# Centre x, turn it, and multiply rstd in later, as a row

## The chip, the cores and the metric

The kernel runs on all 8 cores of one Trainium2 chip. Each core takes 512 of the 4096 tokens (two batches of 2048) and computes their whole output; it reads all 2048 tokens of its batch, since attention needs them. No core waits for another. The metric is device time in microseconds (us) of the slowest core. Engines are called TensorE (PE in the profile, its weight loads PEld), VectorE (DVE), ScalarE (ACT), GpSimd (POOL) and SyncE (SP), which only starts transfers.

## The reference, cut to what matters

```python
xn = (x - mean(x)) / sqrt(var(x) + 1e-5)             # layer norm over 512
q, k = xn @ Wq.T, xn @ Wk.T                          # rank 64
scores = q @ k.T                                     # the same for all 16 heads
attn = softmax(scores)                               # (ones over heads)
s = (attn @ (xn @ Wv.T)) @ Wo.T
ffn = (silu(xn @ w_gate.T) * (xn @ w_up.T)) @ w_down.T    # hidden 2048
out = x + s * silu(ffn)
```

All heads have the same scores, so `attn @ xn @ (Wv.T @ Wo.T)` is all of the attention's output; the product of Wv and Wo is called the fold. All is float32, and precision is kept by splitting: an operand becomes a high part (rounded to float32r) and a rest, and a product becomes three (high x high, high x rest, rest x high). A product of two unsplit float32 operands is one matmul in the program and two instructions in the trace.

## The kernel before, in words

Tiles are 128 partitions by 512 columns. The order of work on every engine is written by hand: each engine has its own program, semaphores join them, and each takes its instructions strictly in order. A table (`put`, L61 to L88) hangs small pieces of work beside the stages of the 16 chunks of the feed-forward part.

*The start.* SyncE queues the loads (L275 to L291): fold chunks 0, 1, 2 (each 512 KB, one quarter of Wv and Wo; Wv's part of chunk 0 goes through ScalarE's queue), the core's own x in four tiles of 256 KB, fold chunk 3, then gate and up weights of chunk 0 (`gu(0)`), `wqk`, `down(0)`, `gu(1)`, the next tokens x(1), the transposed other tokens `xr`, and so on. TensorE computes the fold in four banks: chunk 0 to 2 as split products (`fold_first` L357, `fold_part` L371), for which ScalarE and VectorE make high parts and rests, chunk 3 as whole float32 products (`fold_whole_part` L350). VectorE takes the statistics of own x (L728, L876), ScalarE the square root (L656), VectorE one Newton step (`own_deviation` L742) and the normalisation of the four tiles (`normalize` L752). TensorE turns the tiles (`turn` L383, 16 transposes) between the first three and the last column block of fold chunk 3; ScalarE and VectorE copy the turned x out as high part and rest (`xt_own`, L578 and L759). The first gate product (`first_gate` L439) starts as soon as the first of these is there.

*The feed-forward chunks.* For chunk c TensorE runs gate(c) (12 products into bank 4; chunk 0 uses bank 0), up(c) (12 into bank 5) and down(c-1) (12). ScalarE takes silu out of the gate's bank, VectorE multiplies it with the up bank (`gated`), ScalarE and VectorE split the result. The weights of the next chunk are split meanwhile (`split_gu`, `split_down`). One gate product waits until the silu before it has read the bank (L459).

*Beside them:* `sum_wk` and `centre_wk` take the column mean out of Wk (so keys of raw tokens are keys of centred tokens) and split `wqk`; `own` makes the core's own queries and first keys; `keys` 1 to 3 come from the raw transposed tokens `xr`, which `split_x` splits; `scores` are 16 tiles of 128 keys by 512 queries, whose missing rstd is multiplied on while ScalarE copies them out (L617; own keys have it, L613); `guess` and GpSimd's `other_deviations` (L327) make the rstd of the 12 other token tiles; `norm` normalises those tiles; `find_max` and `shift` prepare the softmax; `exp`, `split_p` and `split_xn` prepare the first tiles of the attention.

*The end.* TensorE multiplies the softmax numerators with xn (`attend` L519), then with the fold, which went to DRAM and back, and VectorE writes x + s * g.

Of the kernel before, what the change touches and what calls it, by code (L numbers as in the profile page):

```python
# [18 lines left out]
F32 = mybir.dt.float32  # L19
# [7 lines left out]
P = 128  # L27
# [18 lines left out]
WARM_UP = 8  # L46
GATE, UP, DOWN, REST = range(4)
# [6 lines left out]
def put(stage, indices, *places):  # L54
# [6 lines left out]
put("stats", range(TT, TILES), (0, GATE), (0, DOWN), (2, UP), (2, DOWN), (3, DOWN), (4, GATE))  # L61
put("load_x", [3], (2, UP))
put("split_x", range(KD), (0, DOWN), (1, GATE))
put("own", [0], (1, UP))
put("split_x", range(KD, KD + 2), (1, DOWN))
put("split_x", range(2 * KD, 3 * KD), (3, GATE), (3, UP))
put("sum_wk", [0], (0, UP))
put("centre_wk", [0], (0, DOWN))
put("store_fold", range(1, KD), (0, DOWN), (1, GATE))
put("guess", [1], (4, UP))  # L70
put("keys", [1], (2, GATE))
put("keys_split", [1], (2, UP))
put("split_x", range(KD + 2, 2 * KD), (2, GATE))
put("keys", [2], (3, GATE))
put("keys_split", [2], (3, UP))
put("keys", [3], (4, GATE))
put("keys_split", [3], (4, UP))
put("scores", range(TILES), (5, GATE), (5, UP), (5, DOWN), (6, GATE), (6, UP), (6, DOWN), (7, GATE), (7, UP))
put("find_max", [0], (7, REST))
put("shift", range(TILES), (8, UP), (9, GATE), (9, UP), (10, GATE), (11, GATE), (12, GATE), (13, GATE), (14, GATE))  # L80
put("norm", range(TT, TILES), (4, DOWN), (6, DOWN), (7, UP), (8, UP), (8, DOWN), (9, DOWN), (10, DOWN), (12, UP),
    (13, DOWN), (14, UP), (14, DOWN), (15, GATE))
EXP_AT = 11
# [4 lines left out]
put("split_xn", range(XN_BESIDE), *[(c, GATE) for c in range(8, HC)])  # L88


def build_program():
# [14 lines left out]
    with ExitStack() as ctx:  # L106
# [54 lines left out]
        p_sum = sb("p_sum", [P, N], F32, after_scores)  # L161
        after_scores.close()
# [8 lines left out]
        run_max = sb("run_max", [P, N], F32)  # L171
# [8 lines left out]
        turned = sb("turned", [P, N], F32)  # L180
        max_row = sb("max_row", [P, N], F32)
        rinv = sb("rinv", [P, TT], F32)
# [12 lines left out]
        GATE_BANK = [0] + [B_GATE] * (HC - 1)  # L195
# [6 lines left out]
        wv_last_loaded = [sem(f"wv_last_loaded{i}") for i in range(2)]  # L202
# [55 lines left out]
        def _(sp):  # L258
# [18 lines left out]
            for j in range(1, KD - 1):  # L277
                load_wvo(j)
# [62 lines left out]
        def _(pe):  # L341
# [158 lines left out]
            for n in range(2):  # L500
                for i in range(3):
                    fold_first(n, i)
# [480 lines left out]
```

## Time and profile before

| | us |
|---|---|
| median of 3 runs (lowest, highest) | 228.12 (228.06, 228.39) |
| the profiled execution's own time | 228.1 |
| its span on the slowest core (core 2); fastest | 226.6; 225.2 |
| TensorE busy | 220.1 (97%) |
| VectorE busy | 159.4 (70%) |
| ScalarE busy | 113.9 (50%) |
| GpSimd busy | 4.3 (2%) |

The span runs from the first to the last instruction of one core; the run's time has 1.5 us more. A busy share is an average over stages with different limits. TensorE's matmuls are pipelined, so a product's own duration (0.39 us for 512 columns of split operands) is longer than the distance to the next one.

### The profile page before, as it was taken

The numbers are of one execution on the slowest core, as the hardware profiler recorded it, in microseconds if no ns is written. First come the engines' busy times: TensorE is split into PE (matmuls) and PEld (weight loads), VectorE is DVE, ScalarE is ACT, GpSimd is POOL, SyncE is SP. The second block draws the span as 40 slices with busy tenths as digits, with TensorE's granted clock in tenths as the row PEclk, the third lists the DMA queues.
The fourth block names the chain that finished last, engine by engine and source line by source line (L and its number), as shares of the span: only waits on it lengthen the run. The fifth ranks groups of instructions, "written<-read, shape, count | busy, mean of one in ns | idle before, by whom it ended". The sixth has DMA issues, their size and how long they took to land.

```text
span 226.6 us, 3437 instructions; the slowest of 8 cores (225.2 to 226.6 us)
## 1 busy us (share of the span) xinstructions
PE 220.1 (97%) x986; PEld 181.9 (80%) x986; DVE 159.4 (70%) x297; ACT 113.9 (50%) x199; POOL 4.3 (2%) x20
## 2 busy tenths in 40 slices
PE   7699999999999999999999999999999999999994
PEld 7576888888888888888888888888888888888883
DVE  2485997986995957588986674988620899962255
ACT  4205887554664556563344288474316999302200
POOL 1000000000005000000000000000000000000000
PEclk9969999999999999999999999999999999999999
DMA  6999987795214030504404412422103900000013
GB/s 145 257 311 306 344 234 307 197 250 204 77 64 137 5 139 1 142 0 140 136 15 130 139 33 108 142 85 57 46 0 97 276 0 1 0 3 0 0 46 139
DMA packets 10193, 26.69 MB, mean 118 GB/s; under 512 B 960, under 2 KB 1984, under 8 KB 9536
## 3 DMA queue, kind: packets, MB, share of 16 engines
q1 hardware_dynamic: 9744, 25.17, 35.7%
q10 hardware_dynamic: 432, 1.31, 1.8%
q8 instruction: 8, 0.13, 0.2%
q14 instruction: 9, 0.07, 0.1%
HBM read 24.38 MB, written 2.10 MB: 117 GB/s over the span
## 4 chain that ended last, share of the span: by engine, by line
PE 94%; DMA 3%; DVE 0%; SPq 0%; ACT 0%; issue 0%; DVEq 0%; ACTq 0%
PE ps L347 43%; PE ps L475 19%; PE ps L521 19%; PE ps L380 3%; PE ps L426 3%; DMA fold_whole<-wvo 3%; PE ps L407 2%; PE ps L354 2%; PE ps L442 1%; PE ps L387 1%; SPq L276 0%; ACT fold_hi L568 0%; DVE g L945 0%; DVE x_res L948 0%; PE ps L395 0%
## 5 line engine op out<-in xcount | busy, mean ns | idle before, releaser
L475 PE MATMUL ps<-xt_own,gu_hi 128*128 128x512 f32 x128 | 39.5, 390 | 0.0
L347 PE MATMUL ps<-xt_own,gu_hi 128*128 128x512 f32 x120 | 36.9, 389 | 0.0
L707 DVE TENSOR_TENSOR gu_lo<-gu_whole,gu_hi 128x512 fp32r<-128x512 f32 x32 | 21.9, 687 | 13.1 <-ACT gu_hi L568 13.1
L475 PEld LDWEIGHTS ps<-xt_own,gu_hi 128*128 128x128 f32 x128 | 23.9, 188 | 5.0 <-issue 0.2
L568 ACT ACTIVATE gu_hi<-gu_whole 128x512 fp32r<-128x512 f32 x32 | 19.1, 624 | 14.9 <-DMA gu_whole<-wgu 14.9
L347 PEld LDWEIGHTS ps<-xt_own,gu_hi 128*128 128x128 f32 x120 | 22.5, 188 | 4.7
L475 PE MATMUL ps<-xt_own,gu_lo 128*128 128x512 f32 x64 | 24.9, 389 | 0.0
L347 PE MATMUL ps<-down_hi,gated_hi 128*128 128x512 f32 x64 | 24.9, 389 | 0.0
L347 PE MATMUL ps<-down_lo,gated_hi 128*128 128x512 f32 x64 | 24.9, 389 | 0.0
L347 PE MATMUL ps<-down_hi,gated_lo 128*128 128x512 f32 x64 | 24.9, 389 | 0.0
L521 PE MATMUL ps<-p_hi,xn_hi 128*128 128x512 f32 x64 | 24.9, 389 | 0.0
L521 PE MATMUL ps<-p_lo,xn_hi 128*128 128x512 f32 x64 | 24.9, 389 | 0.0
L521 PE MATMUL ps<-p_hi,xn_lo 128*128 128x512 f32 x64 | 24.9, 389 | 0.0
L347 PE MATMUL ps<-xt_own,gu_lo 128*128 128x512 f32 x60 | 23.4, 389 | 0.0
L568 ACT ACTIVATE gated_hi<-gated_whole 128x512 fp32r<-128x512 f32 x16 | 10.1, 631 | 17.2 <-DVE gated_whole L918 15.5
L860 DVE TENSOR_TENSOR p_sum<-p_sum,p_whole 128x512 f32<-128x512 f32 x15 | 10.3, 685 | 9.9 <-ACT p_whole L622 9.9
L672 ACT ACTIVATE silu<-ps 128x512 f32<-128x512 f32 x16 | 9.6, 598 | 10.1 <-PE ps L347 9.9
L475 PEld LDWEIGHTS ps<-xt_own,gu_lo 128*128 128x128 f32 x64 | 12.0, 188 | 2.5
L347 PEld LDWEIGHTS ps<-down_lo,gated_hi 128*128 128x128 f32 x64 | 12.0, 188 | 2.5
L521 PEld LDWEIGHTS ps<-p_lo,xn_hi 128*128 128x128 f32 x64 | 12.0, 188 | 2.5
L347 PEld LDWEIGHTS ps<-down_hi,gated_lo 128*128 128x128 f32 x64 | 12.0, 188 | 2.5
L521 PEld LDWEIGHTS ps<-p_hi,xn_lo 128*128 128x128 f32 x64 | 12.0, 188 | 2.5
(127 smaller groups left out, 375.4 us busy)
## 6 DMA issues: line engine op xcount, KB each, us to landing
gu_whole<-wgu SPq DMA_DIRECT2D x16, 512.0 KB, 4.9
down_whole<-wdown SPq DMA_DIRECT2D x16, 256.0 KB, 3.3
xn_whole<-x SPq DMA_DIRECT2D x3, 1024.0 KB, 11.2
xr_whole<-xt SPq DMA_DIRECT2D x2, 1024.0 KB, 17.4
fold_whole<-wvo SPq DMA_DIRECT2D x2, 512.0 KB, 7.5
xn_whole<-x SPq DMA_DIRECT2D x4, 256.0 KB, 9.2
fold_scratch<-fold_out SPq DMA_DIRECT2D x1, 1024.0 KB, 6.2
xr_whole<-xt ACTq DMA_DIRECT2D x1, 1024.0 KB, 8.1
```

Of the source, the lines that this page charges most:

```text
L347: ins = mm(dst, stat(a), mov(b), start=(first and i == 0), stop=(last and i == 2))
L354: mm(ps[:, k, :], fold_whole[:, KD - 1, WV, k * P:(k + 1) * P], fold_whole[:, KD - 1, WO, :], start=False, stop=True).then_inc(fold_done, 1)
L380: mm(ps[:, k, :], fold[a][:, j, WV, k * P:(k + 1) * P], fold[b][:, j, WO, :], start=False, stop=False)
L387: one = nc.tensor.transpose(ps[:, TURN_BANKS[k], t * P:(t + 1) * P], xn_whole[:, t, k * P:(k + 1) * P], ident[:])
L407: last = mm(ps[:, B_SIDE, :], wkk[:, k, :], (xr_hi, xr_lo)[b][n % 2][:, k, :], start=(k == 0 and b == HI), stop=(k == KD - 1 and b == LO))
L426: last = mm(ps[:, B_SIDE + j % 2, :], keys[:, j * P:(j + 1) * P], qs[:, h, :], start=(h == HI), stop=(h == LO))
L475: last = mm(ps[:, B_UP, :], (gu_hi, gu_lo)[a][c % 2][:, 1, k, :], xt_own[:, b, k, :], start=(k == 0 and i == 0), stop=(k == KD - 1 and i = ...
L521: last = mm(ps[:, B_AX + k, :], xn[a][:, j, k * P:(k + 1) * P], p[b][:, j, :], start=(j == 0 and i == 0), stop=(j == TILES - 1 and i == 2))
L568: return nc.scalar.activation(dst, src, ACT.Copy)
L672: nc.scalar.activation(silu[:, c % 2, :], ps[:, GATE_BANK[c], :], ACT.Silu).then_inc(silu_done, 1)
L707: return nc.vector.tensor_tensor(dst, whole, first.bitcast(F32), ALU.subtract)
L860: nc.vector.tensor_tensor(p_sum[:], p_sum[:], p_whole[:, j, :], ALU.add).then_inc(summed, 1)
```

## The change

1. Own x is only centred before it is turned; its rstd is left out of `xt_own`. Tiles 0 and 1 are centred by GpSimd, tiles 2 and 3 by VectorE, each as soon as its mean is known.
2. rstd of own tokens is made by VectorE (a reciprocal) and GpSimd (one Newton step), laid out by GpSimd and spread by a VectorE transpose into a row over tokens (`rstd_row`). It is multiplied onto each gate product (a new VectorE instruction per chunk, ahead of silu), onto the own queries, onto the own scores (as for other tokens) and, at the end, onto the down product inside silu. The up product keeps no rstd; the last silu supplies it.
3. In the attention, x is centred while it is split, and rstd goes onto the softmax numerators while they are split; the 16 normalisations fall away.
4. All four fold chunks are loaded ahead of own x. Chunks 0 and 1 are whole float32 products, chunks 2 and 3 split ones; the rest of chunk 3's Wo is made by GpSimd. gu(0) is loaded in two halves.
5. The small work beside the chunks is laid out anew, mostly about one chunk later, and up(0) goes to bank 1.

```diff
+CENTRED_BY_POOL = 2
+HIGH_FIRST = (9, 11, 12, 13, 14,)
+LOW_FIRST = (9, 11, 13, 14,)
...
+put("stats", range(TT, TILES), (0, DOWN), (1, REST), (2, UP), (3, UP), (4, GATE), (4, REST))
+put("own_split", [0], (1, REST))
+put("load_x", [3], (3, GATE))
+put("store_fold", range(2, KD), (0, GATE))
+put("sum_wk", [0], (1, GATE))
+put("split_x", range(KD), (0, REST), (0, REST))
+put("centre_wk", [0], (1, UP))
+put("own", [0], (1, DOWN))
+put("keys", [1], (2, DOWN))
+put("keys_split", [1], (3, GATE))
+put("split_x", range(KD, 2 * KD), (2, REST), (3, GATE))
+put("keys", [2], (3, DOWN))
+put("keys_split", [2], (4, UP))
+put("split_x", range(2 * KD, 3 * KD), (4, DOWN), (4, REST))
+put("keys", [3], (5, UP))
+put("keys_split", [3], (5, UP))
+put("guess", [1], (5, DOWN))
+put("scores", range(TILES), (6, UP), (6, DOWN), (7, GATE), (7, UP), (7, DOWN), (8, GATE), (8, UP), (8, DOWN))
+put("find_max", [0], (8, REST))
+put("shift", range(TILES), (9, UP), (9, REST), (10, UP), (10, DOWN), (11, UP), (12, UP), (13, UP), (14, UP))
+EXP_AT = 12
+put("split_xn", range(XN_BESIDE), (7, GATE), (8, GATE), (9, GATE), (10, GATE), (10, DOWN), (11, GATE), (12, REST), (14, DOWN))
...
-            for j in range(1, KD - 1):
+            for j in range(1, KD):
                 load_wvo(j)
             for t in range(TT):
                 sp.dma_start(xn_whole[:, t, :], x[t]).then_inc(x_loaded[t], 16)
-            sp.dma_start(fold_whole[:, KD - 1, WO], wvo[KD - 1, :, WO]).then_inc(wvo_loaded[KD - 1], 16)
-            for i, half in enumerate(HALVES):
-                sp.dma_start(fold_whole[:, KD - 1, WV, half], wvo[KD - 1, :, WV, half]).then_inc(wv_last_loaded[i], 16)
-            load_gu(0)
+            for part in (GATE, UP):
+                sp.dma_start(gu_whole[0][:, part], wgu[0, :, part]).then_inc(gu_first_loaded[part], 16)
...
+            def last_wo_rest():
+                pool.wait_ge(wo_hi_ready, 2)
+                nc.gpsimd.tensor_tensor(fold_lo[:, KD - 1, WO], fold_whole[:, KD - 1, WO],
+                                        fold_hi[:, KD - 1, WO].bitcast(F32), ALU.subtract).then_inc(last_wo_lo, 1)
+
+            def centre(t):
+                pool.wait_ge(aggr_ready, t + 1)
+                nc.gpsimd.tensor_tensor(xn_whole[:, t, :], xn_whole[:, t, :], mv[:, t, 0:1].broadcast_to([P, DIM]),
+                                        ALU.subtract).then_inc(centred_pool, 1)
+
+            def own_deviation():
+
+                v, w, r = mv[:, 0:TT, 1], newton[:, 0:TT], rstd[:, 0:TT]
+                link(nc.gpsimd.tensor_scalar(var[:, 0:TT], v, EPS, None, ALU.add))
+                pool.wait_ge(own_guess, 1)
+                link(nc.gpsimd.tensor_tensor(w, r, r, ALU.mult))
+                link(nc.gpsimd.tensor_tensor(w, w, var[:, 0:TT], ALU.mult))
+                link(nc.gpsimd.tensor_scalar(w, w, -0.5, 1.5, ALU.mult, ALU.add))
+                nc.gpsimd.tensor_tensor(r, r, w, ALU.mult).then_inc(own_rstd, 1)
+
+            def lay_out_rstd():
+
+                pool.wait_ge(own_rstd, 1)
+                by_quad = own_cols[0:QUAD, :].rearrange("p (t q) -> p q t", q=QUADS)
+                for q in range(QUADS):
+                    nc.gpsimd.tensor_copy(by_quad[:, q, :], rstd[q * QUAD:(q + 1) * QUAD, 0:TT]).then_inc(own_cols_ready, 1)
+                pool.wait_ge(own_cols_ready, QUADS)
+                for q in range(1, QUADS):
+                    nc.gpsimd.tensor_copy(own_cols[q * QUAD:(q + 1) * QUAD, :], own_cols[0:QUAD, :]).then_inc(own_cols_ready, 1)
...
+            last_wo_rest()
+            for t in range(CENTRED_BY_POOL):
+                centre(t)
+            pool.wait_ge(aggr_ready, TT)
+            own_deviation()
+            lay_out_rstd()
...
+            def fold_first(n):
+
+                pe.wait_ge(wv_first_loaded[n], 16)
+                pe.wait_ge(wo_first_loaded[n], 16)
                 blocks = [(0, 0)] if n == 0 else [(0, 1), (1, 0), (1, 1)]
                 for v, o in blocks:
                     for k in (2 * v, 2 * v + 1):
+                        mm(ps[:, k, HALVES[o]], fold_whole[:, 0, WV, k * P:(k + 1) * P], fold_whole[:, 0, WO, HALVES[o]],
+                           start=(o == 0), stop=False)
+
+            def fold_second():
+                pe.wait_ge(wvo_loaded[1], 16)
+                for k in range(KD):
+                    mm(ps[:, k, :], fold_whole[:, 1, WV, k * P:(k + 1) * P], fold_whole[:, 1, WO, :],
+                       start=False, stop=False)
+
+            def fold_split(j, i, blocks):
 
                 a, b = SPLIT[-i]
                 if i == 0:
+                    pe.wait_ge(wo_hi_ready, j - 1)
+                    pe.wait_ge(wv_hi_ready, j - 1)
+                elif a == LO:
+                    pe.wait_ge(wv_lo, j - 1)
+                elif j < KD - 1:
+                    pe.wait_ge(wo_lo, 1)
                 else:
+                    pe.wait_ge(last_wo_lo, 1)
+                for k in blocks:
+                    last = mm(ps[:, k, :], fold[a][:, j, WV, k * P:(k + 1) * P], fold[b][:, j, WO, :],
+                              start=False, stop=(j == KD - 1 and i == 2))
+                    if j == KD - 1 and i == 2:
+                        last.then_inc(fold_done, 1)
...
+                if t < CENTRED_BY_POOL:
+                    pe.wait_ge(centred_pool, t + 1)
+                else:
+                    pe.wait_ge(centred_dve, t - CENTRED_BY_POOL + 1)
...
-                wait(pe, silu_done, c)
+                if GATE_BANK[c - 1] == B_GATE:
+                    pe.wait_ge(gate_scaled, c)
...
+                fold_first(n)
+            fold_second()
+            for i in range(3):
+                fold_split(2, i, range(KD))
+            for i in range(3):
+                fold_split(KD - 1, i, range(KD - 1))
             for t in range(TT):
                 turn(t)
+            for i in range(3):
+                fold_split(KD - 1, i, [KD - 1])
...
-                copy(p_hi[:, j, :], p_whole[:, j, :]).then_inc(p_hi_ready, 1)
+                nc.scalar.activation(p_hi[:, j, :], p_whole[:, j, :], ACT.Copy, scale=rstd[:, j:j + 1]
+                                     ).then_inc(p_hi_ready, 1)
...
+            for k in range(2):
+                store_fold(k)
             act.wait_ge(aggr_ready, TT)
             nc.scalar.activation(std[:], mv[:, 0:TT, 1], ACT.Sqrt, bias=eps_col[:, 0:1]).then_inc(std_ready, 1)
-            store_fold(0)
             split_gu(0, GATE)
-            split_gu(0, UP)
             for k in range(KD):
...
+                if c in HIGH_FIRST:
+                    split_gu(c + 1, GATE)
                 beside(stages, (c, GATE))
-                act.wait_ge(gate_done, c + 1)
-                wait(act, mul_done, c - 1)
-                nc.scalar.activation(silu[:, c % 2, :], ps[:, GATE_BANK[c], :], ACT.Silu).then_inc(silu_done, 1)
-                if 0 < c < HC - 1:
+                act.wait_ge(gate_scaled, c + 1)
+                nc.scalar.activation(silu[:, c % 2, :], silu[:, c % 2, :], ACT.Silu).then_inc(silu_done, 1)
+                if 0 < c < HC - 1 and c not in HIGH_FIRST:
...
-                nc.scalar.activation(g[:, t, :], ps[:, t, :], ACT.Silu).then_inc(g_ready, 1)
+                nc.scalar.activation(g[:, t, :], ps[:, t, :], ACT.Silu, scale=rstd[:, t:t + 1]).then_inc(g_ready, 1)
...
+            def centre(t):
+                dve.wait_ge(aggr_ready, t + 1)
+                nc.vector.tensor_scalar(xn_whole[:, t, :], xn_whole[:, t, :], mv[:, t, 0:1], None, ALU.subtract
+                                        ).then_inc(centred_dve, 1)
+
...
+            def guess_own():
                 dve.wait_ge(std_ready, 2)
+                nc.vector.reciprocal(rstd[:, 0:TT], std[:]).then_inc(own_guess, 1)
+
+            def spread_rstd():
+                dve.wait_ge(own_cols_ready, 2 * QUADS - 1)
+                nc.vector.transpose(rstd_row[:].rearrange("p (b i) -> p b i", i=QUAD),
+                                    own_cols[:].unsqueeze(2).broadcast_to([P, QUADS * TT, QUAD])).then_inc(rstd_row_ready, 1)
+
+            def scale_gate(c):
+
+                dve.wait_ge(gate_done, c + 1)
+                dve.wait_ge(rstd_row_ready, 1)
+                wait(dve, mul_done, c - 1)
+                nc.vector.tensor_tensor(silu[:, c % 2, :], ps[:, GATE_BANK[c], :], rstd_row[:], ALU.mult
+                                        ).then_inc(gate_scaled, 1)
 
...
+                dve.wait_ge(own_done, 1)
+                dve.wait_ge(rstd_row_ready, 1)
+                dve.wait_ge(wkk_ready, 2)
+                nc.vector.tensor_tensor(k_low[:], ps[0:RANK, B_SIDE, :], rstd_row[0:RANK, :], ALU.mult).then_inc(q_scaled, 1)
+
+            def split_own(_):
+                dve.wait_ge(q_scaled, 1)
                 dve.wait_ge(own_hi, 1)
-                rest(qs[0:RANK, LO, :], ps[0:RANK, B_SIDE, :], qs[0:RANK, HI, :])
-                rest(qs[RANK:P, LO, :], ps[0:RANK, B_SIDE, :], qs[0:RANK, HI, :])
+                rest(qs[0:RANK, LO, :], k_low[:], qs[0:RANK, HI, :])
+                rest(qs[RANK:P, LO, :], k_low[:], qs[0:RANK, HI, :])
...
+                nc.vector.scalar_tensor_tensor(p_lo[:, j, :], p_whole[:, j, :], rstd[:, j:j + 1],
+                                               p_hi[:, j, :].bitcast(F32), ALU.mult, ALU.subtract).then_inc(p_lo_ready, 1)
...
+            for j in range(2, KD):
                 dve.wait_ge(wvo_loaded[j], 16)
                 nc.vector.tensor_copy(fold_hi[:, j, WV], fold_whole[:, j, WV]).then_inc(wv_hi_ready, 1)
+                dve.wait_ge(wv_hi_ready, j - 1)
+                rest(fold_lo[:, j, WV], fold_whole[:, j, WV], fold_hi[:, j, WV]).then_inc(wv_lo, 1)
+                if j < KD - 1:
+                    dve.wait_ge(wo_hi_ready, j - 1)
+                    rest(fold_lo[:, j, WO], fold_whole[:, j, WO], fold_hi[:, j, WO]).then_inc(wo_lo, 1)
+            for t in range(TT):
                 statistics(t)
+                aggregate(t)
+                if t >= CENTRED_BY_POOL:
+                    centre(t)
+            guess_own()
...
+            spread_rstd()
             split_gu(1, GATE)
-            split_gu(1, UP)
             for c in range(HC):
+                if c in LOW_FIRST:
+                    split_gu(c + 1, GATE)
                 beside(stages, (c, GATE))
-                if 0 < c < HC - 1:
+                scale_gate(c)
+                if c == 0:
+                    split_gu(1, UP)
+                elif c < HC - 1 and c not in LOW_FIRST:
                     split_gu(c + 1, GATE)
                 beside(stages, (c, UP))
```

## Rows read from the trace of the kernel before

**Rows 1.** TensorE waits, core 2: who for whom, total us, times, longest.

```profile
PE ps L380 <- ACT fold_hi L568: 1.9, 1, 1.9
```

**Rows 2.** List of cores: span, mean granted TensorE clock.

```profile
core 1: 225.2 us, clock 1.000
core 2: 226.6 us, clock 0.992
```

**Rows 3.** Chain that ended last, core 2: start us, us, what.

```profile
1.96 7.01 DMA fold_whole<-wvo
...
9.93 7.32 PE ps L380 x24
17.25 2.58 PE ps L354 x6
19.82 1.75 PE ps L387 x16
...
22.43 2.78 PE ps L442 x12
...
27.30 0.17 PE ps L395 x2
...
103.52 2.72 PE ps L475 x12
```

**Rows 4.** The same chain on core 6, up to 30 us.

```profile
10.17 5.70 PE ps L380 x24
```

**Rows 5.** Core 2 by stretch: us, busy by engine, PEclk, DMA share, GB/s.

```profile
12.00:13.00 1.00, 1.00 (x4) 0.81 (x3) 1.00 (x3) 0.00 (x0) 0.00 (x0) 0.50 1.07 293
```

**Rows 6.** The same chain on core 1, up to 30 us.

```profile
6.15 9.37 DMA fold_whole<-wvo
...
21.07 2.78 PE ps L442 x12
```

**Rows 7.** ScalarE in time order, core 2: start, us, instruction, idle before.

```profile
10.44 0.63 ACT L568 ACTIVATE fold_hi<-fold_whole 128x512 fp32r<-128x512 f32 x1 [0.76 <-DMA fold_whole<-wvo]
...
21.34 2.07 ACT L568 ACTIVATE xt_own<-ps 128x512 fp32r<-128x512 f32 x4 [1.50 <-PE ps L387]
...
25.40 1.14 ACT L568 ACTIVATE gu_hi<-gu_whole 128x512 fp32r<-128x512 f32 x2
...
28.53 1.15 ACT L568 ACTIVATE xr_hi<-xr_whole 128x512 fp32r<-128x512 f32 x2 [0.99 <-DMA xr_whole<-xt]
```

**Rows 8.** VectorE by line: shapes, count, busy us, mean ns, idle before.

```profile
L728 DVE BATCH_NORM_STATS2 stats<-xn_whole 128x6 f32<-128x512 f32 x16 | 10.3, 680 | 0.0
...
L756 DVE TENSOR_SCALAR xn_whole<-xn_whole,mv,rstd 128x512 f32<-128x512 f32 x16 | 8.4, 542 | 2.8 <-POOL rstd L335 2.7
```

**Rows 9.** GpSimd by line, the same columns.

```profile
L332 POOL TENSOR_TENSOR newton<-rstd 128x12 f32<-128x12 f32 x3 | 1.3, 437 | 66.0 <-DVE rstd L739 65.7
...
L316 POOL TENSOR_SCALAR_AFFINE_SELECT ident<-ident 128x128 f32<-128x128 f32 x1 | 0.3, 294 | 0.2 <-POOL ident L314 0.2
```

**Rows 10.** VectorE in order of time, core 2.

```profile
26.12 1.29 DVE L707 TENSOR_TENSOR gu_lo<-gu_whole,gu_hi 128x512 fp32r<-128x512 f32 x2 [0.47 <-ACT gu_hi L568]
...
101.88 0.70 DVE L818 STREAM_TRANSPOSE turned<-run_max 128x512 f32<-128x512 f32 x1
...
105.71 0.71 DVE L835 STREAM_TRANSPOSE max_row<-whole_row 128x512 f32<-128x512 f32 x1
```

**Rows 11.** GpSimd in order of time, core 2.

```profile
67.60 0.63 POOL L332 TENSOR_TENSOR newton<-rstd 128x12 f32<-128x12 f32 x1 [65.67 <-DVE rstd L739]
...
72.46 0.21 POOL L335 TENSOR_TENSOR rstd<-rstd,newton 128x12 f32<-128x12 f32 x1
```

**Rows 12.** Transfers by line (page): count, size, us to landing.

```profile
gu_whole<-wgu SPq DMA_DIRECT2D x16, 512.0 KB, 4.9
```

**Rows 13.** ScalarE by line: shapes, count, busy us, mean ns, idle before.

```profile
L617 ACT ACTIVATE p_whole<-ps,rstd 128x512 f32<-128x512 f32 x12 | 8.2, 685 | 6.8 <-PE ps L426 6.8
...
L568 ACT ACTIVATE p_whole<-ps 128x512 f32<-128x512 f32 x4 | 2.3, 595 | 1.8 <-PE ps L426 1.8
```

More of the change, by code:

```diff
@@ L201, in build_program @@
         x_loaded = [sem(f"x_loaded{t}") for t in range(TT + BLOCKS - 1)]
-        wv_last_loaded = [sem(f"wv_last_loaded{i}") for i in range(2)]
+        gu_first_loaded = [sem(f"gu_first_loaded{i}") for i in range(2)]
         wqk_loaded = sem("wqk_loaded")
@@ L467, in up @@
             def up(c):
-                wait(pe, mul_done, c)
+                if c == 0:
+                    pe.wait_ge(fold_copied, 2)
+                elif UP_BANK[c - 1] == B_UP:
+                    pe.wait_ge(mul_done, c)
                 for k in range(KD):
@@ L474, in up @@
                             pe.wait_ge(gu_hi_ready, 2 * c + 2)
-                        last = mm(ps[:, B_UP, :], (gu_hi, gu_lo)[a][c % 2][:, 1, k, :], xt_own[:, b, k, :],
+                        last = mm(ps[:, UP_BANK[c], :], (gu_hi, gu_lo)[a][c % 2][:, 1, k, :], xt_own[:, b, k, :],
                                   start=(k == 0 and i == 0), stop=(k == KD - 1 and i == 2))
@@ L570, in split_gu @@
             def split_gu(c, part):
-                act.wait_ge(gu_loaded[c % 2], 16 * (c // 2 + 1))
+                if c == 0:
+                    act.wait_ge(gu_first_loaded[part], 16)
+                else:
+                    act.wait_ge(gu_loaded[c % 2], 16 * ((c + 1) // 2))
                 copy(gu_hi[c % 2][:, part], gu_whole[c % 2][:, part]).then_inc(gu_hi_ready, 1)
@@ L594, in make_keys @@
                 act.wait_ge(keys_done, n)
-                wait(act, k_sum_ready, n - 1)
+                if n == 1:
+                    act.wait_ge(own_lo, 1)
+                else:
+                    act.wait_ge(k_sum_ready, n - 1)
                 copy(k_low[:], ps[RANK:P, B_SIDE, :]).then_inc(k_low_ready, 1)
@@ L648, in _ @@
             act.wait_ge(std_ready, 1)
-            for i, half in enumerate(HALVES):
-                act.wait_ge(wo_first_loaded[i], 16)
-                copy(fold_hi[:, 0, WO, half], fold_whole[:, 0, WO, half]).then_inc(wo_hi_ready, 1)
-            for j in range(1, KD - 1):
+            for j in range(2, KD):
                 act.wait_ge(wvo_loaded[j], 16)
                 copy(fold_hi[:, j, WO], fold_whole[:, j, WO]).then_inc(wo_hi_ready, 1)
+            for k in range(2):
+                store_fold(k)
             act.wait_ge(aggr_ready, TT)
             nc.scalar.activation(std[:], mv[:, 0:TT, 1], ACT.Sqrt, bias=eps_col[:, 0:1]).then_inc(std_ready, 1)
-            store_fold(0)
             split_gu(0, GATE)
-            split_gu(0, UP)
             for k in range(KD):
                 turn(k)
+            split_gu(0, UP)
             act.wait_ge(wqk_loaded, 16)
```

148 lines of the change are left out of this document (42 added, 106 removed).

## The prediction

> **What bounds the kernel now.** I read the list of cores first, then TensorE's waits, then the chain of waits on three cores, then the durations. The reader is to see that TensorE, once fold chunk 1 is there, never waits again: 1.9 us before that chunk is its last wait [rows 1], and from 9.93 us on the chain on core 2 is one unbroken stream of products. So the time can fall only if the first gate product starts earlier, and it rises by every wait that is cut into the stream.
>
> The start differs by core. On the slowest, core 2 (226.6 us, mean clock 0.992 [rows 2]), the 24 products of chunks 1 and 2 took 7.32 us [rows 3]; on core 6 they took 5.70 us [rows 4]. At 12 us core 2 was granted 0.50 [rows 5], the 1.2 GHz level, after it had idled for those 1.9 us: 1.6 us lost. A core that kept 2.4 GHz waited for the end of the fold instead: on core 1 the last fold transfer, queued behind own x, landed at 6.15 + 9.37 = 15.5 us, and its first gate ended at 21.07 + 2.78 = 23.85 us [rows 6]; on core 2 at 22.43 + 2.78 = 25.2 us [rows 3]. What follows is equally long on both: 226.6 - 25.2 = 201.4 us and 225.2 - 23.85 = 201.35 us [rows 2, 3, 6]. The profiled run took 228.1 us, 1.5 us more than its slowest span; that is the median of the runs (228.12 us).
>
> **The change part by part: TensorE's start.** Twelve products in 2.72 us give 0.227 us for one of split operands, six instructions in 2.58 us, two to a product, 0.86 us for a whole f32 one [rows 3]. Chunk 0 becomes 8 whole products of half width (3.44 us) in place of 24 split ones of half width (2.72 us). It ended at 9.93 - 1.88 = 8.05 us [rows 1, 3], so now at 8.8 us at the latest. Chunk 1's transfer ended at 1.96 + 7.01 = 9.0 us [rows 3] and keeps its place in the queue; whole products need no copy of it and start at 9.1 us. Then 4 whole products, 3.44 us (to 12.5 us); chunk 2 in 12 split ones, 2.72 us (15.3); chunk 3 in 9, 2.04 us (17.3); turns 1.75 us [rows 3] (19.05); its last 3 products, 0.68 us (19.75); first gate 2.78 us: 22.5 us. Work sets this and no longer the last transfer, so it should be nearly equal on every core.
>
> What has to be there in time. Chunk 2 landed at 10.4 us [rows 7] and the 1.5 MB behind it at 15.5 us, so 0.5 MB takes 1.7 us: chunk 3 lands near 12.1 us and is used from 15.3 us. Own x, now the last of the same 3 MB, takes 15.5 us; statistics 0.68 us, centring 0.54 us [rows 8] and about 0.5 us for the aggregation and hops make its last tile ready at 17.2 us, and TensorE turns it from 19.05 - 0.44 = 18.6 us. On core 1, 1.4 us are to spare.
>
> GpSimd gets three 128x512 instructions of two inputs: the rest of chunk 3's wo, and the centring of tiles 0 and 1. No row has that shape. From below it is 0.44 us, the 128x12 TensorTensor; from above that one scaled by its width, 0.44 x 512 / 12 = 19 us, which counts its fixed part 43 times. Nearest in size is the 128x128 select of 0.29 us, four times of which are 1.2 us [rows 9]; I take that. The rest is then done by 14.4 us (needed at 16.6), the two tiles by 15.7 and 16.9 us (needed at 17.3 and 17.7), all beside TensorE's fold products. Up to 1.6 us each this costs nothing; above, turns are late by twice the excess. The Trainium skill (GPSIMD Engine Reference, 3.1 Elementwise and 8 Key points) puts a two-input instruction at about 2.6 cycles per element, by estimate 1.1 us here, which leaves the sum as it is. It also says that GpSimd shares its SBUF interfaces with VectorE and contends with instructions of two SBUF inputs, as the rests are; by that both would stretch here, and rival 3 is that case.
>
> **First two chunks.** On ScalarE the way from the first copy of xt_own to the first copy of gu(1) is 25.40 - 21.34 = 4.06 us; gu(0)'s up copy moves in between, 0.52 us (two in 1.14 us, one in 0.62) [rows 7]. The first copy can start at 18.95 us, after the first turn of the last tile, so gu(1) starts at 23.5 us and its rest is there at 24.9 us. On VectorE the transpose that spreads rstd (0.71 us, as for max_row [rows 10]) stands ahead of that rest, and is hidden behind ScalarE if GpSimd has laid out rstd by 23.3 us. It has 11 small instructions to do after the guess at 18.6 us; 12 of the Newton kind took 72.67 - 67.60 = 5.07 us [rows 11], so 11 take 4.6 us: 23.2 us, just in time. Gate 1 is reached at 22.5 + 2.72 = 25.2 us. I take no wait; bounds 0 and 0.5 us.
>
> VectorE's queue is the next to be late. Back to back one instruction takes 0.60 us of it (two in 1.29 us, one in 0.69 [rows 10]). From 24.9 us: scaled gate product and the other rest of gu(1) (to 26.1), 0.3 us for silu, which stands behind two fold copies on ScalarE, then gated, the rest of down, two statistics, the rest of gated (to 29.4), four xr rests (31.8), centring wk with its hop (32.45), the rest of wqk (33.15). The own product inside down(0) needs that last one and is reached at 25.2 + 2.72 + 0.17 + 2.72 + 2.04 = 32.85 us [rows 3]: a new wait of 0.4 us with the hop. xr landed at 28.5 us, where ScalarE already waits for it [rows 7]; gu(2), x(2) and the fold's store now join the queue 3 us earlier, beside xr. If it lands 1 us later the wait is 0.7 us longer. I take 0.8 us, bounds 0.3 and 2.0 us. Gate 2 then starts at 37 us; its rests are ready by 36.2 us, gu(2) being issued at 25.3 us with 4.9 us to landing [rows 12].
>
> **Later chunks.** VectorE gets 16 x 0.69 = 11.0 us of scaled gates and loses 16 normalisations of 0.54 us, gets two centrings back and does fewer fold copies: some 3 us more than now, in all. A gate's bank is wanted two stretches of 2.72 us after the gate. The fullest chunk is 8: six basic instructions and six running maxima of 0.60 us, one split, and find_max with 106.42 - 101.88 = 4.5 us [rows 10] make 12.3 us, against 8.16 + 6 x 0.45 = 10.9 us of TensorE: 1.4 us over, covered by those 5.4 us; uncovered it would cost 1.4 us. ScalarE gets an operand per partition in 36 instructions, 0.685 instead of 0.595 us [rows 13]: 3.2 us on an engine that is half idle, nothing on the path.
>
> **Sum.** 22.5 + 201.4 + 0.8 = 224.7 us, 0.2 us more on the core whose chunk 1 or xr lands last, and 1.5 us around the span: **226.4 us**, 0.75% less than now.
>
> **Rivals.** 1. A core still falls to 1.2 GHz in the fold. For: core 2 did. Against: of the idling ahead of it only some 0.3 us are left. Price as on core 2, 1.6 us: 228.0 us, no change to tell.
> 2. The first two chunks eat the gain: xr lands 3 us later, or own x does, so that turns start late. For: xr is waited for even now, and 2.5 MB come beside it. Against: gu(2) is issued only 3.2 us ahead of xr's landing and takes 4.9 us itself. Price 1.4 us over the sum: 227.8 us.
> 3. Slower: GpSimd's wide instructions and VectorE's hold each other up. A duration d delays the turns by 2 x (d - 1.6); at 3 us that is 2.8 us: 229.2 us. It decides the sign from d = 2.7 us. For: no row shows the shape. Against: that is more than twice the scaled select.
> 4. More gain: nothing is late, own does not wait, and the start is 0.2 us shorter: 22.3 + 201.4 + 1.5 = 225.2 us.
>
> **How the numbers follow.** This kernel's measurement can't tell 0.2%, 0.46 us, from no change. Chances: forecast 0.54, rival 1 0.15, rival 2 0.13, rival 3 0.08, rival 4 0.10. Faster than 227.66 us are the forecast, rival 4, a fifth of rival 1 and half of rival 2: 0.74. Slower than 228.58 us are rival 3 and a fifth of rival 1: 0.11. The rest, 0.15, is no change. The range is 225.2 to 228.1 us, from rival 4 to rival 1; what lies outside is rival 3 and some of rivals 1 and 4. The forecast's own range is 225.6 to 227.3 us.
>
> **What would show it.** Right: the first gate ends near 22.5 us on all cores, with no wait for a transfer ahead of the turns; one wait near 33 us, at own, for the rest of wqk; no wait of TensorE from gate 2 on, and the same 201 us (and that wait) behind the first gate. Wrong: a turn that waits for GpSimd; gate 1 waiting for a rest of gu or for rstd's row; half the clock after 9 us; any wait of TensorE after 40 us.

## The result, and the profile after

The changed kernel took 248.56 us, median of 6 runs (248.23 to 249.55), against 228.25 us before (6 runs, 227.74 to 228.99): 1.090 times as long, 95% interval 1.086 to 1.093. The forecast was 226.4 us. The comparisons of times take executions whose two dies agree; of the changed kernel those are executions in which all eight cores ran at a mean clock of 0.88, so this ratio sets them against undisturbed ones of before, and the two losses below are told apart by single cores.

The cores come first, as in [rows 2]:

```profile
core 2: 230.4 us, clock 0.998
core 3: 228.6 us, clock 1.000
...
core 6: 246.9 us, clock 0.877
core 7: 246.9 us, clock 0.877
```

Cores 0, 1, 4 and 5 look like 6 and 7 (245.9 to 246.7 us). There are two losses here. Six cores ran at 0.88 and took some 20 us longer than before; the two that kept their clock still took 2 to 5 us longer than the 225.2 to 226.6 us of before [rows 2].

**The clock.** Core 7 by stretch; columns as in [rows 5], the third last is the granted clock:

```profile
9.00:10.00 1.00, 0.98 (x3) 0.51 (x3) 0.00 (x0) 0.00 (x0) 0.00 (x0) 0.95 1.01 365
10.00:11.00 1.00, 1.00 (x3) 0.45 (x2) 0.35 (x1) 0.37 (x1) 0.00 (x0) 0.81 1.03 291
...
168.00:170.00 2.00, 2.00 (x9) 1.69 (x8) 1.03 (x3) 1.99 (x4) 0.00 (x0) 0.81 0.00 0
170.00:172.00 2.00, 2.00 (x9) 1.65 (x9) 2.00 (x5) 2.00 (x4) 0.00 (x0) 0.90 0.91 168
172.00:174.00 2.00, 2.00 (x11) 1.63 (x10) 2.00 (x4) 0.02 (x1) 0.00 (x0) 1.00 0.66 234
```

TensorE has hardly paused when the clock falls from 1.0 to 0.81, near 9.7 us, and is just as busy when it comes back, near 171 us. This is neither 2.4 GHz (1.0) nor the 1.2 GHz of [rows 5] (0.50). The chain on the same core tells what it costs:

```profile
9.16 4.34 PE ps L406 x8
13.50 5.51 PE ps L422 x21
...
21.91 3.15 PE ps L489 x12
25.06 3.15 PE ps L526 x12
```

Twelve products take 3.15 us here, 2.72 at full clock [rows 3]: of 161 us, 161 x (1 - 2.72 / 3.15) = 22 us are lost.

**The waits at full clock.** TensorE's waits on core 2 (columns as in [rows 1]) and pieces of its chain:

```profile
PE ps L454 <- DVE xr_lo L767: 1.5, 1, 1.5
PE ps L548 <- POOL eps_col L320: 1.4, 1, 1.4
PE ps L390 <- DVE gu_lo L767: 0.9, 1, 0.9
PE ps L390 <- DVE silu L823: 0.7, 2, 0.5
PE ps L400 <- DMA fold_whole<-wvo: 0.5, 1, 0.5
PE ps L406 <- DMA fold_whole<-wvo: 0.3, 1, 0.3
PE ps L473 <- ACT p_whole L673: 0.3, 1, 0.3
```

```profile
9.62 3.67 PE ps L406 x8
13.29 4.81 PE ps L422 x21
18.10 1.75 PE ps L434 x16
...
20.58 2.99 PE ps L489 x12
...
118.92 0.61 DVE silu L823
119.66 2.97 PE ps L390 x12
```

The first gate ends at 20.58 + 2.99 = 23.57 us; 230.4 - 23.57 = 206.8 us follow, 5.4 more than before. Of these, 3.4 us are the waits behind the first gate: keys 3 (L454), the rests of gu, the gate product that now waits for VectorE to scale the gate before it (L823), a score copy. Most of the rest are restarts: the products behind a wait take some 0.25 us more (12 of them 2.97 us and not 2.72), six times in what follows. On core 7 not one of these waits is listed: longer products hide them.

### The profile page after: what moved, and what is told of

It reads as the page before. It is cut to its first block, busy times and chain, and to the rows that moved or that the text cites. A ratio compares the mean times of both kernels' runs of the same rounds, so it can differ in the third digit from the quotient of the medians.

```text
span 246.9 us, 3434 instructions; the slowest of 8 cores (228.6 to 246.9 us)
## 1 busy us (share of the span) xinstructions
PE 241.3 (98%) x978; PEld 199.3 (81%) x978; DVE 163.6 (66%) x292; ACT 115.7 (47%) x197; POOL 11.5 (5%) x35
## 4 chain that ended last, share of the span: by engine, by line
PE 95%; DMA 3%; DVE 0%; issue 0%; SPq 0%; DVEq 0%
PE ps L390 45%; PE ps L526 20%; PE ps L572 18%; PE ps L473 3%; DMA fold_whole<-wvo 3%; PE ps L422 3%; PE ps L454 3%; PE ps L406 2%; PE ps L489 1%; PE ps L434 1%; SPq L285 0%; DVE g L1021 0%; DVE x_res L1024 0%; PE ps L442 0%; DVEq L1023 0%
## 5 line engine op out<-in xcount | busy, mean ns | idle before, releaser
L526 PE MATMUL ps<-xt_own,gu_hi 128*128 128x512 f32 x128 | 43.8, 427 | 0.0
L390 PE MATMUL ps<-xt_own,gu_hi 128*128 128x512 f32 x120 | 41.4, 430 | 0.0
L526 PEld LDWEIGHTS ps<-xt_own,gu_hi 128*128 128x128 f32 x128 | 27.4, 214 | 5.6
L390 PEld LDWEIGHTS ps<-xt_own,gu_hi 128*128 128x128 f32 x120 | 25.8, 216 | 5.2
L619 ACT ACTIVATE gu_hi<-gu_whole 128x512 fp32r<-128x512 f32 x32 | 19.5, 622 | 19.8 <-DMA gu_whole<-wgu 19.8
L526 PE MATMUL ps<-xt_own,gu_lo 128*128 128x512 f32 x64 | 27.3, 427 | 0.0
L390 PE MATMUL ps<-down_hi,gated_hi 128*128 128x512 f32 x64 | 27.2, 425 | 0.0
L390 PE MATMUL ps<-down_lo,gated_hi 128*128 128x512 f32 x64 | 27.2, 424 | 0.0
L390 PE MATMUL ps<-down_hi,gated_lo 128*128 128x512 f32 x64 | 27.1, 424 | 0.0
L732 ACT ACTIVATE silu<-silu 128x512 f32<-128x512 f32 x16 | 10.1, 632 | 35.6 <-DVE silu L823 35.6
L390 PE MATMUL ps<-xt_own,gu_lo 128*128 128x512 f32 x60 | 25.7, 429 | 0.0
L390 PEld LDWEIGHTS ps<-down_hi,gated_hi 128*128 128x128 f32 x64 | 13.6, 212 | 2.8
L673 ACT ACTIVATE p_whole<-ps,rstd 128x512 f32<-128x512 f32 x16 | 10.8, 685 | 9.8 <-PE ps L473 9.8
L880 DVE TENSOR_TENSOR run_max<-p_whole,run_max 128x512 f32<-128x512 f32 x15 | 10.4, 691 | 7.3 <-ACT p_whole L673 7.0
## 6 DMA issues: line engine op xcount, KB each, us to landing
xr_whole<-xt SPq DMA_DIRECT2D x2, 1024.0 KB, 17.2
```

What stands on the lines that cost most here:

```text
L390: ins = mm(dst, stat(a), mov(b), start=(first and i == 0), stop=(last and i == 2))
L526: last = mm(ps[:, UP_BANK[c], :], (gu_hi, gu_lo)[a][c % 2][:, 1, k, :], xt_own[:, b, k, :], start=(k == 0 and i == 0), stop=(k == KD - 1 a ...
L619: return nc.scalar.activation(dst, src, ACT.Copy)
L673: nc.scalar.activation(p_whole[:, j, :], ps[:, B_SIDE + j % 2, :], ACT.Copy, scale=rstd[:, j:j + 1]).then_inc(s_copied, 1)
L732: nc.scalar.activation(silu[:, c % 2, :], silu[:, c % 2, :], ACT.Silu).then_inc(silu_done, 1)
L880: nc.vector.tensor_tensor(run_max[:], p_whole[:, j, :], run_max[:], ALU.max).then_inc(s_maxed, 1)
```

## The experiments

There were six lists of runs: the first, then e1 to e4, e5 to e8, e9 to e12, e13 to e16, and e17 with e18. Within one list every kernel ran on one chip beside the kernel before. T1, T2 and so on are rival explanations; each is put in words in the expectation that names it first. The low clock always struck the two cores 0 and 1, 2 and 3, 4 and 5, or 6 and 7 together, so the table counts pairs, over all executions; the full-clock column is the mean span of the cores in pairs that kept it.

| run | pairs at the low clock | kernel before beside it | full clock, us |
|---|---|---|---|
| changed kernel, first runs | 27 of 32 | not listed by core; six runs of 229.0 us at most | 229.7 |
| e1_all_split | 8 of 24 | 9 of 40 | 228.9 |
| e2_before_whole | 6 of 16 | 9 of 40 | 226.2 |
| e3_before_filled | 4 of 36 | 9 of 40 | 226.7 |
| e4_old_fold | 14 of 36 | 9 of 40 | 230.3 |
| e5_changed_again | 26 of 32 | 3 of 44 | 229.5 |
| e6_chunk0_whole | 15 of 24 | 3 of 44 | 229.0 |
| e7_pause | 11 of 32 | 3 of 44 | 230.2 |
| e8_keys3_later_load | 11 of 32 | 3 of 44 | 231.6 |
| e9_load_between | 10 of 28 | 7 of 44 | 227.9 |
| e10_before_load_order | 16 of 24 | 7 of 44 | 226.6 |
| e11_vector_centres | 12 of 24 | 7 of 44 | 229.6 |
| e12_split_filled | 2 of 24 | 7 of 44 | 229.4 |
| e13_whole_filled | 0 of 16 | 12 of 68 | 229.5 |
| e14_split_varied | 0 of 24 | 12 of 68 | 229.3 |
| e15_before_whole_filled | 0 of 48 | 12 of 68 | 225.8 |
| e16_stats_later | 10 of 24 | 12 of 68 | 228.4 |
| e17_changed_filled | 16 of 16 | 0 of 44 | none |
| e18_repaired | 16 of 24 | 0 of 44 | 228.4 |

The kernel before has 31 of 240 in all and 225.7 to 225.9 us at full clock.

### One part undone, or one part alone

All split: chunks 0 and 1 of the fold as split products again.

```diff
-            fold_second()
+            for i in range(3):
+                fold_second(i)        # and three fold_first(n, i), with their copies and rests
```

> Changed kernel, but fold chunks 0 and 1 are split products again (ScalarE and VectorE make their high parts and rests); loads, centring, rstd row and layout stay. T1 (the whole f32 products at the start set off the granted clock of 0.81): no 0.81 in the profile, 229 to 232 us. T2 (any start of TensorE without pauses sets it off): the pause ahead of chunk 1 comes back, but chunk 3 is denser than before; 0.81 from about 15 us, 245 to 249 us. T3 (GpSimd's wide instructions or the centred operand set it off): 0.81 as in the changed kernel, 247 to 250 us.

Measured: 1.021 times the kernel before (1.015 to 1.026), in executions without any pair at the low clock. So the other parts cost 2% by themselves. But 8 of 24 pairs fell (9 of 40 of the kernel before), too many for T1 as it was put.

The kernel before with those whole products alone:

```diff
-                for i in range(3):
-                    fold_first(n, i)
+                fold_first(n)
+            fold_second()
```

> Kernel before, with one part of the change alone: fold chunks 0 and 1 as whole f32 products without copies or rests of them; chunk 2 split, chunk 3 whole behind own x as before. T1: 0.81 from about 10 us on, 244 to 250 us. T2: the pause ahead of chunk 1 shrinks from 1.9 to about 0.2 us, so 0.81 as well on cores where nothing else waits. T3: no 0.81, 226 to 229 us.

Measured: no gain at full clock (226.2 against 225.9 us), and 6 of 16 pairs at the low clock against 9 of 40, too few executions to separate.

Part 4 undone in the changed kernel (chunk 3 behind own x and whole, chunks 0 to 2 split):

> Changed kernel with part 4 undone: fold chunk 3 loaded behind own x, chunks 0 to 2 split and chunk 3 whole, as before; centring (GpSimd two tiles), rstd row and the new layout stay. T1 and T2: clock 1.0, 228 to 231 us, the price of parts 1, 2, 3 and 5 alone. T3: 0.81 from about 20 us on, 244 to 250 us.

Measured: 14 of 36 pairs low, where T1 and T2 expected none and T3 all. At full clock 230.3 us: centring, the row of rstd and the new layout carry the whole loss of about 4 us without the fold's part.

The load order alone in the kernel before:

```diff
             for j in range(1, KD - 1):
                 load_wvo(j)
+            # the three transfers of fold chunk 3, from behind own x
```

> Kernel before with the load order of the change alone: fold chunk 3 ahead of own x; everything else, the normalisation and the layout too, as before. If the last fold transfer holds up the start: the turns wait for the normalisation of the last tile instead, the first gate ends near 22.6 us and not at 23.9 to 25.2; spans of 223.8 to 225.5 us, 226 to 227 us in all, 0.4% faster. If own x is then just as late: first gate at 24 to 25 us and 228 to 229 us. Share of pairs of cores at clock 0.88: as the kernel before (under 0.25).

Measured: 16 of 24 pairs low against 7 of 44, and at full clock 0.8 us slower, not faster. The chain on core 3 shows why:

```profile
6.96 8.95 DMA xn_whole<-x
...
18.57 0.56 DVE xn_whole L756
19.13 0.14 issue
19.27 2.00 PE ps L387 x16
21.27 0.86 PE ps L354 x2
22.12 2.78 PE ps L442 x12
```

Own x landed at 6.96 + 8.95 = 15.9 us, the turns now follow VectorE's normalisation behind it, and the first gate begins at 22.12 us; on core 1 before, behind the last fold transfer, it began at 21.07 [rows 6]. What was taken from one transfer was given to the other.

GpSimd's centring undone (`CENTRED_BY_POOL = 0`, all split):

> The all-split variant of the changed kernel, VectorE centring all four tiles (none by GpSimd; the rest of chunk 3's wo stays on GpSimd). If GpSimd's wide instructions hold VectorE up: VectorE's statistics lose their gaps of 0.2 us, and the turns come no later than before in spite of two more instructions of 0.5 us on VectorE (first gate ends at 23 to 25 us, as in the all-split variant). If they don't: turns 1.0 us later, first gate at 24 to 26 us, spans 1 us longer (mean 230 us).

Measured: 229.6 us against 228.9, and turns that wait 0.9 to 2.3 us for centring on seven of the eight cores of the profile (all split: 1.1 us at most). The gaps of 0.2 us between statistics stay, for the aggregations stand in them. So GpSimd's centring seems to pay, by some 0.7 us; the two means come from two lists, in which the kernel before had 225.8 and 225.9 us.

### What makes the clock fall

> The changed kernel once more, unaltered, beside the kernel before on one chip. T4 (the fall of the clock to 0.81 comes by chance to pairs of cores, in every kernel of this family, and the change only makes it more frequent): both kernels show cores at a mean clock of 0.88 and at 1.0; among the pairs of cores over all executions the share at 0.88 is well under a half before and over a half after. T1 or T2 as a fixed cause: every pair of the changed kernel at 0.88 in every execution, none of before. T5 (only chance and the chip, not the kernel): the same share in both. At 0.88 spans of 245 to 248 us in all cases; at 1.0, 226 to 234 us for the change.

Measured: T4. On one chip, 3 of 44 pairs before and 26 of 32 after; 225.8 and 229.5 us at full clock; 246.7 and 246.6 us at the low one. On a low pair the change costs nothing. But a run takes the time of its slowest core: of 16 executions of the changed kernel none was without a low pair; of the kernel before 35 of the 60 listed were.

Chunk 0 alone as whole products:

> Changed kernel with chunk 1 split again, chunk 0 whole: half of the whole f32 products. T1 (the whole products): a share of pairs at 0.88 between that of all split and that of the changed kernel; T2 (no pause at the start): about that of all split, since the pause ahead of chunk 1 is back; T5: as the kernel before. At clock 1.0 spans of 226 to 232 us.

Chunk 1 held back until chunk 2 has landed:

```diff
                 pe.wait_ge(wvo_loaded[1], 16)
+                pe.wait_ge(wvo_loaded[2], 16)
```

> Changed kernel, but the whole products of chunk 1 wait until chunk 2 has landed as well: a pause of TensorE of some 1.5 to 2.5 us ahead of them, as the kernel before has one; the number of whole products is unchanged. T1: the share of pairs at 0.88 as in the changed kernel. T2: the share falls to that of the kernel before. T5: as the kernel before. At clock 1.0, 1 to 2 us longer than the changed kernel.

Measured: 15 of 24 with half of the whole products, as T1 has it. With the pause 11 of 32 fell, against 26 of 32 unchanged: fewer, which T1 did not expect, but not the 3 of 44 of the kernel before that T2 expected. Then pauses were filled with products that nobody reads, in the kernel before and in the all-split variant (the edit of e12 is shown):

```diff
+            for _ in range(12):
+                mm(ps[:, B_SIDE, :], fold_hi[:, 0, WV, 0:P], fold_hi[:, 0, WO, :], start=True, stop=True)
             for i in range(3):
                 fold_second(i)
```

> Kernel before, with 7 split products into an unused bank ahead of chunk 1 and 5 ahead of chunk 3, whose results nobody reads: TensorE has no pause at the start, but no more whole f32 products than before. T1: clock 1.0 throughout, 226 to 228 us. T2: 0.81 from 10 to 17 us on, 244 to 250 us. T3: clock 1.0, 226 to 228 us.

> The all-split variant of the changed kernel with 12 split products into an unused bank ahead of chunk 1, so that TensorE has no pause there and no whole f32 products at all. T1 (whole products raise the share of pairs at clock 0.88): the share stays at that of the all-split variant, 0.2 to 0.45. T2 (an unbroken start raises it): 0.6 to 0.9, as in the changed kernel (0.81).

> The all-split variant of the changed kernel with three whole f32 products (2.6 us) into an unused bank ahead of chunk 1, of the same operands as the 12 split ones (2.7 us) of the run before: only the kind of the products differs. T1 (whole products raise the share of pairs of cores at clock 0.88): 0.6 to 0.9 against 0.08 there and about 0.35 without any filling. T6 (what the filling does is to keep TensorE from a pause, whatever its kind): 0.0 to 0.15. T7 (the filling was light because its operands repeat): 0.0 to 0.15 here, 0.35 or more in the next run.

> The same with 12 split products whose operands change from one to the next (chunk 0's own: high, rest, four column blocks). T1 and T6: 0.0 to 0.15 of the pairs at clock 0.88, as with repeated operands. T7: 0.35 or more. Spans at clock 1.0: 227 to 232 us.

> The kernel before with two whole f32 products (1.7 us) into an unused bank ahead of chunk 1, where 7 split ones (1.6 us) gave 0.11 of the pairs at clock 0.88 and nothing 0.15. T1: 0.3 or more. T6 and T7: 0.2 or less. Spans at clock 1.0: 225 to 228 us.

Measured: 6 of 148 in these five, whatever the kind of the filling or its operands. T2 (a start without pauses) falls. T1 missed as well: it expected 0.6 to 0.9 in e13 and 0.3 or more in e15, and none of 16 and none of 48 fell. T7 (repeated operands) expected 0.35 or more in e14, and none of 24 fell. Filling looked like a cure. The last two runs tested that. The first filled the changed kernel's own short pauses:

> The changed kernel with its whole products of chunks 0 and 1, and further ones into an unused bank behind the first quarter of chunk 0 (two of half width) and ahead of chunk 1 (three), 3.4 us in all, so that TensorE has no pause up to the turns. T1 (a run of whole products raises the share of pairs of cores at clock 0.88): 0.8 or more. T6 (pauses and the resuming behind them raise it, and filling them takes it away in any kernel): 0.15 or less, spans of 227 to 233 us at clock 1.0.

```profile
PEclk9988888888888888888888888888999999999999
```

That row of the page (40 slices, tenths of full clock) is the rule here: 16 of 16 pairs, 252.67 us, 1.108 times the kernel before (1.105 to 1.111). With more whole products in a row every pair fell, and T6 falls. The second had the filling of e12 ahead of the same products:

> The all-split variant with the transfer at the end of gate 3's list, the statistics of two tiles one chunk later, and 12 split products that fill the pause ahead of chunk 1. T6: no more than 0.1 of the pairs at clock 0.88 (0.42 without the filling). At clock 1.0 the first gate ends at 23.5 to 25 us, what follows takes 203 to 205 us: spans of 226.5 to 230 us, 230 to 231.5 us in all, still 1% above the kernel before.

Measured: 16 of 24, against 2 of 24 there. Up to 48 us its program is that of e12, which ran in another list and on another chip, and in the profile of e18 the clock fell at 14 to 15 us. So the share also changes from one list of runs to the next by what the kernel does not set. The kernel before had 9 of 40 and 0 of 44 on the same chip.

What this shows: the fall comes to some pairs of cores in some executions of a kernel and not in others, the kernel before included. On one chip the change raised the share from 3 of 44 to 26 of 32. More work early (whole products in a row; the load order alone) went with a higher share in the same list, but e13 and e15 go against it. One rule for all starts is not found: e13's whole filling had none, e17's all. What in the change sets the fall off stays open.

### The waits behind the first gate

The load of the last transposed tokens (1 MB on ScalarE's queue) starts 0.1 us after gu(4) in the changed kernel, and gu(4) takes 8.0 us (core 3) instead of 4.9 [rows 12].

```diff
-put("load_x", [3], (3, GATE))
+put("load_x", [3], (4, GATE))
```

> The all-split variant of the changed kernel with one transfer moved: the load of the last transposed tokens (1 MB on ScalarE's queue) is issued in chunk 4 and no longer in chunk 3, where it starts 0.1 us after gu(4) and that takes 8.0 us. At clock 1.0: if that transfer makes VectorE late and so the 1.5 us wait at keys 3, gu lands after some 5 us, the wait falls below 0.3 us and spans lose 1 to 2 us (224.5 to 229.5 us); if the full queue of VectorE alone does it, the wait stays at 1.2 to 1.5 us and spans at 226 to 231.6 us.

Measured: the opposite in the mean, 231.6 us against 228.9 for all split. On core 4 it started with the next gu at 58.49 us:

```profile
58.49 9.66 DMA gu_whole<-wgu
...
68.23 0.64 ACT gu_hi L630
...
68.96 0.70 DVE gu_lo L781
...
69.91 4.58 PE ps L390 x12
```

gu(5) took 9.66 us, gate 5 waited 3.8 us, and after that wait the clock was at 0.50, the 1.2 GHz level, from 71 to 73 us: its 12 products took 4.58 us. Core 7 fared alike (9.3 us, a wait of 3.4 us). On core 5 gu(5) was issued 0.5 us ahead of the other transfer; it took 4.4 us at most, and no gate waited. That two transfers that start together make gu late is shown; the place chosen was as bad as the one left. The next run put it between two gu, behind the copies of gate 3's list (near 51 us):

> The all-split variant of the changed kernel, with the load of the last transposed tokens issued by ScalarE at the end of its list for gate 3 (near 52 us) and no longer at its start (48.7 us, 0.1 us after gu(4)), nor in chunk 4 (58.5 us, with gu(5), which cost 3.8 us at gate 5). If two transfers that start together make VectorE late: gu(4) lands after some 5 to 6 us, gu(5) too, the wait at keys 3 falls from 1.5 to below 0.5 us, spans at clock 1.0 fall by 1 to 2 us against the all-split variant (mean 228.9 us). If VectorE's queue is full by itself: wait and spans as there.

Measured: 227.9 us, 1.0 us better. gu(4) now takes 3.7 to 5.6 us on the eight cores, but keys 3 still waits, 0.6 us on core 3, 1.0 on core 1 (1.3 at most), behind the statistics in VectorE's queue. Then also two statistics moved from (4, REST) to (5, DOWN):

> The all-split variant with the transfer moved to the end of gate 3's list, and besides the statistics of the last two token tiles one chunk later (behind down 4 and not ahead of the last rests for keys 3). If VectorE's queue is what keys 3 waits for: its wait of 0.6 to 1.3 us falls below 0.2 us and what follows the first gate takes 202.4 to 204 us (203.2 to 205.2 before the edit); if ScalarE or the transfer: unchanged. A third theory, that the new layout is late in many small places, expects less than half of the gap to the 201.4 us of the kernel before to close.

Measured: 228.4 us, no better than 227.9. Keys 3 waits no more, or 0.4 us at most, on these cores, but the first scores now wait for ScalarE (core 0):

```profile
PE ps L482 <- ACT p_whole L684: 0.4, 1, 0.4
```

On cores 0, 1, 4 and 5, 203.5 to 205.8 us follow the first gate. With both repairs and the filling (e18) it is 203.1 to 204.5 us, against 201.4 before. The changed kernel has 2.7 to 5.4 us too much there on the four full-clock cores of its two profiles, e18 still 1.7 to 3.1: somewhat less than half came back. What is left lies in short waits, for VectorE's scaled gate, its gated product and ScalarE's score copies; no run took these away.

No variant beat the kernel before at full clock. The nearest is e15, 1.001 times (0.998 to 1.004).

## Why the prediction was wrong

**The step that failed first** is the rivals' clock. Rival 1 knew one loss of clock: the fall to 1.2 GHz after idling, 1.6 us. The 0.81 clock was in none of the cases, since no row of the one profile of before shows it; yet 31 of 240 pairs of the kernel before have it. It is worth 17 us on a core of the changed kernel (246.6 - 229.6) and 21 us before, where no waits vanish under the longer products. The sum took TensorE's 0.227 us for a product as given for every start; at 0.81 it is 3.15 / 12 = 0.262 us. What made the fall so much more frequent in the changed kernel, 26 of 32 pairs for 3 of 44, is not known.

**The start**, 22.5 us: measured at full clock 23.57 on core 2 and 20.96 + 2.92 = 23.88 on core 3. TensorE's terms nearly held on core 2: chunk 1's products began at 9.62 us (9.1 forecast; 8.8 to 9.6 on the eight cores), took 3.67 us for 3.44, those of chunks 2 and 3 4.81 for 4.76, the turns 1.75, and the first gate 2.99 for 2.78. These make up the 1.07 us, half of them the later transfer of chunk 1. What failed on core 3 is "its last tile ready at 17.2 us": it was ready at 19.5, and the turns, with 1.4 us to spare by the forecast, waited 0.7 us. That step followed the transfers alone. The rows of VectorE follow each other without a pause from 10.66 to 19.5 us: two copies and three rests of chunks 2 and 3 stand ahead of the statistics, which therefore begin at 14.57 us; four of these with their aggregations, and two centrings, fill the rest. One of those rests took 1.73 us where 0.69 is usual, beside GpSimd's. On core 3, VectorE first, then GpSimd:

```profile
12.92 1.73 DVE L767 TENSOR_TENSOR fold_lo<-fold_whole,fold_hi 128x512 fp32r<-128x512 f32 x1
14.57 0.68 DVE L788 BATCH_NORM_STATS2 stats<-xn_whole 128x6 f32<-128x512 f32 x1
```

```profile
12.81 1.29 POOL L336 TENSOR_TENSOR fold_lo<-fold_whole,fold_hi 128x512 fp32r<-128x512 f32 x1 [10.88 <-ACT fold_hi L619]
15.68 2.04 POOL L341 TENSOR_TENSOR xn_whole<-xn_whole,mv 128x512 f32<-128x512 f32 x2 [1.58 <-DVE mv L956]
```

The same two on core 2:

```profile
13.05 0.69 DVE L767 TENSOR_TENSOR fold_lo<-fold_whole,fold_hi 128x512 fp32r<-128x512 f32 x1
13.20 1.70 POOL L336 TENSOR_TENSOR fold_lo<-fold_whole,fold_hi 128x512 fp32r<-128x512 f32 x1 [11.26 <-ACT fold_hi L619]
```

On each of the eight cores the one of the two that starts second is the long one: VectorE's, 1.68 to 1.78 us for 0.69, on cores 1, 3 and 5, and GpSimd's, 1.60 to 1.73 us for 1.28, on the other five. So GpSimd's size, forecast at 1.2 us, was 1.28 to 1.73 for the rest and 1.02 for a centring, and rival 3's mechanism was there, in one instruction of each core and for 1.0 us on core 3. The Trainium skill (GPSIMD Engine Reference, 8 Key points) warns of just that pair, and here the rows bear it out. On core 2 the last tile was ready at 18.7 us and no turn waited: VectorE's queue used up the slack on both cores, and the held-up rest made the wait on core 3.

**The first two chunks**: the wait of 0.8 us at own did not come; no wait between the first gate and 57 us is listed on core 2. The term was 0.8 us too high.

**The later chunks** were forecast hidden, at 0 us; measured 3.3 us (core 3) and 5.4 us (core 2). The step that failed is the term put at nothing because those 5.4 us cover VectorE's work even in the fullest chunk. "A gate's bank is wanted two stretches of 2.72 us after the gate" holds by itself, but the scaling that frees the bank stands in VectorE's queue behind rests of gu, and these behind a transfer: on core 2 one scaling ran from 118.92 to 119.53 us, and the gate that waited for it began at 119.66. Before, ScalarE's silu freed it. These waits make 0.7 us on core 2. The largest one, 1.5 us, has nothing to do with a gate's bank. Chunk 8's overrun, the one place that was worked out, was not where it failed first: keys 3 in chunk 5 was, in part by the transfer beside gu(4) (1.5 us of wait, 0.6 to 1.3 with that transfer moved) and in part by the statistics ahead of its rests (0.4 at most with two of them moved too). No queue past chunk 2 was followed instruction by instruction.

**The sum at full clock** would have been 23.57 + 206.8 + 1.5 = 231.9 us: the sign was wrong even without the clock. All split, whose executions include undisturbed ones, says the same (1.021).

## What to carry to other kernels

One profile of a kernel shows one draw: list the granted clock of every core over many executions before a dense start is made denser, for the slowest of eight cores pays for any that falls. On an engine that runs in order, an instruction that is put between a bank and its reader inherits every wait that stands ahead of it in that queue, transfers too; follow such a queue through each chunk, not through the fullest alone. Here the start waited for two transfers, and it gained nothing when they changed places (e10).

## What the runs showed of the hardware

The fall to 0.81 struck pairs of cores, began between 9.5 and 31 us in the profiles, and ended after 158 to 164 us, on all 52 cores that show it, with TensorE as busy as ahead of it. Of the 235 low pairs of all runs six, in three executions without a profile, had a mean clock of 0.82 to 0.86 and spans of 250 to 260 us; there the fall lasted longer or went lower, and no trace shows which. The Trainium skill (TensorE: Matmul & The Clock Gate, Part 1) has a peak-current limit at 13/16 of the clock, which takes a whole die once a third core of it starts dense products, and holds while they last. The level agrees (0.81); the other two do not: cores 2 and 3 of the profile stayed at 1.0 while 0 and 1 of the same die fell, the kernel before ran eight busy cores at 1.0 in 35 of 60 executions, and the clock came back under load. A wait of TensorE cost some 0.25 us on top, in the 12 products behind it (2.97 for 2.72 us).

Two 128x512 subtractions with two inputs, on VectorE and on GpSimd, that started within some 0.5 us of each other did not run side by side at full speed: in the 14 profiles that have this pair, the one that started second took 1.6 to 1.8 us on every core, whichever engine it was. The 512 KB load of a gu took 6.2 to 9.7 us where the 1 MB load on ScalarE's queue started up to 0.13 us after it (the changed kernel, e1, e8), and 3.7 to 5.6 us in e9, where that started 1.8 us later or more.
